# Turning P, and layer 2's Q and K, by VectorE blocks and a block exchange through DRAM

### What is the reference?

```python
x = layernorm(x + attn(x, w_qkv, w_o))            # layer 1
x = layernorm(x + xattn(x, ctx, Wq, Wk, Wv, Wo))  # layer 2
x = layernorm(x + ffn(x))

def attn(x):
    q, k, v = split(x @ w_qkv)
    scores = einsum('bqhgd,bkhd->bhgqk', q, k) * scale
    attn = softmax(scores + bias)                 # causal, 128 keys
    return einsum('bhgqk,bkhd->bqhgd', attn, v) @ w_o

def xattn(x, ctx):
    kv = concat([ctx, x])                         # 256 keys
    q, k, v = rms_norm(x @ Wq), rms_norm(kv @ Wk), kv @ Wv
    return (softmax(q @ k.T * scale) @ v) @ Wo    # per head
```

### What does the change do?

P of both layers, and Q and K of layer 2, are no longer turned by TensorE. VectorE turns the 32x32 blocks within each group of 32 partitions, SyncE writes the result to DRAM in four transfers, one per group of partitions, and reads it back in one, so that the blocks land in the partition group that they belong to. ScalarE and VectorE then make the high and low parts from that SBUF tile, where they read PSUM before. PV of a step runs two steps after its scores, where it was one. The K and V projection, the norm of Q and K and their turn run two steps ahead. The last two steps of layer 2 keep TensorE's turn of P; layer 1's K is still turned by TensorE. SyncE's loop over groups is unrolled, with weight loads placed between the exchanges, and the order of work at the layer boundary is rearranged. The core of the diff:

```diff
+BY_PE = STEPS - 2
...
+        pT = alloc(top, "pT", [P, HPG * 2 * S])
+        PT = alloc(top, "PT", [P, HPG * 2 * S])
+        qkT = alloc(top, "qkT", [P, 4, HPG + 2, 32])
+        QKt = alloc(top, "QKt", [P, 4, HPG + 2, 32])
+        dP = [nc.dram_tensor(f"turned_p{a}", (2, 4, 32, 4, HPG * (a + 1) * 32), F32, kind="Internal").ap() for a in range(2)]
+        dQK = nc.dram_tensor("turned_qk", (2, 4, 32, 4, (HPG + 2) * 32), F32, kind="Internal").ap()
...
+            def send_p(a, g, b):
+
+                s = B * g + b
+                n = HPG * (a + 1) * S
+                sp.wait_ge(dve_tp[a], s + 1)
+                for q in range(4):
+                    sp.dma_start(dP[a][b % 2, :, :, q, :].rearrange("k r c -> r k c"),
+                                 pT[32 * q:32 * q + 32, 0:n].rearrange("r (k c) -> r k c", k=4)).then_inc(p_out[a], 16)
+
+            def fetch_p(a, g, b):
+                s = B * g + b
+                n = HPG * (a + 1) * S
+                need(sp, dve_p[a], (a + 1) * s)
+                if a == 1 and peeled(g) and s == 0:
+                    sp.wait_ge(dve_p[0], STEPS)
+                sp.wait_ge(p_out[a], 64 * (s + 1))
+                sp.dma_start(PT[:, 0:n], dP[a][b % 2].rearrange("k r q c -> (k r) (q c)")).then_inc(p_in[a], 16)
+
+            def send_qk(g, b):
+
+                t2 = B * g + b + 2
+                sp.wait_ge(dve_tq, t2 + 1)
+                sp.wait_ge(dve_tk, t2 + 1)
+                for q in range(4):
+                    sp.dma_start(dQK[b % 2, :, :, q, :].rearrange("k r c -> r k c"),
+                                 qkT[32 * q:32 * q + 32].rearrange("r k n c -> r k (n c)")).then_inc(qk_out, 16)
+
+            def fetch_qk(g, b):
+                t2 = B * g + b + 2
+                need(sp, dve_q[1], t2)
+                need(sp, dve_k[1], t2)
+                sp.wait_ge(qk_out, 64 * (t2 + 1))
+                sp.dma_start(QKt[:, :, :, :].rearrange("p q n c -> p (q n c)"),
+                             dQK[b % 2].rearrange("k r q c -> (k r) (q c)")).then_inc(qk_in, 16)
...
+                if by_dma(a, g, b, 0):
+                    send_p(a, g, b)
+                if a == 1 and live(g, b, 2):
+                    send_qk(g, b)
+                if by_dma(a, g, b, 0):
+                    fetch_p(a, g, b)
+                if a == 1 and live(g, b, 2):
+                    fetch_qk(g, b)
...
-            def turn_q(g, b):
...
-                for h in range(HPG):
-                    mm = pe.transpose(ps[:, B_T, h * S:(h + 1) * S], qraw[:, h * HD:(h + 1) * HD], ident[:, :])
...
                 if live(g, b, 0):
                     scores(a, g, b)
-                if out_first:
+                if tail and live(g, b, -2):
                     project_out(a, g, b)
-                if live(g, b, -1):
-                    turn_probs(a, g, b)
-                if early_kv and a == 0:
-                    project_kv(a, g, b)
-                if q_live(a, g, b):
-                    if a == 0:
-                        project_q(a, g, b)
-                    else:
-                        project_q_heads(g, b)
-                if early_kv and a == 1:
-                    project_kv(a, g, b, 0)
+                if a == 1 and peeled(g) and BY_PE < s <= STEPS:
+                    turn_probs(s - 1)
+                if by_dma(a, g, b, -2):
+                    weigh_values(a, s - 2, b - 2)
+                if a == 1 and live(g, b, 2):
+                    project_kv(1, g, b)
+                    project_q_heads(g, b)
...
+            def high_probs(a, s):
+
+                if by_pe(a, s):
+                    act.wait_ge(pt_done, s - BY_PE + 1)
+                else:
+                    act.wait_ge(p_in[a], 16 * (s + 1))
+                if a == 1 and isinstance(s, int) and s == 0:
+                    act.wait_ge(pv_done[0], STEPS)
+                need(act, pv_done[a], s)
+                for j in range(a + 1):
+                    if by_pe(a, s):
+                        high(PH[j][:, :], ps[:, B_T + j, :]).then_inc(act_p[a], 1)
+                    else:
+                        high(by_q(PH[j][:, :]), turned_p(a, j)).then_inc(act_p[a], 1)
...
+                if by_dma(a, g, b, -1):
+                    high_probs(a, s - 1)
...
+                if a == 1 and live(g, b, 2):
+                    high_new_values(1, s + 2, b + 2)
+                if a == 1 and b == 5 and refill:
+                    split_wkv(w + 1)
+                if a == 1 and live(g, b, 1):
+                    act.wait_ge(qk_in, 16 * (s + 2))
+                    need(act, sc_done[1], s)
+                    if peeled(g) and s == -1:
+                        act.wait_ge(sc_done[0], STEPS)
+                    high(QH[:, (b + 1) % 2, :, 0:S].rearrange("p h (q c) -> p h q c", c=32), QKt[:, :, 0:HPG, :].rearrange("p q h c -> p h q c")).then_inc(act_qh, 1)
+                    high(KHL[:, (b + 1) % 2, 0].rearrange("p (q m) -> p q m", q=4),
+                         QKt[:, :, HPG:HPG + 2, :].rearrange("p q j c -> p q (j c)"), qkw[:, 0:1]).then_inc(act_k[1], 1)
-                if a == 1 and q_live(a, g, b):
...
-                    act.activation(qraw[:, :], ps[:, B_P0, :], ACT.Copy).then_inc(act_qraw, 1)
...
+                if a == 1 and live(g, b, 2):
+                    act.wait_ge(dve_tq, s + 3)
                     need(act, dve_qms, s + 2)
                     for h in range(HPG):
+                        x = act.activation(ps[:, B_T, h * HD:(h + 1) * HD], ps[:, B_P0, h * HD:(h + 1) * HD], ACT.Square,
+                                           accum_out=qss[:, h:h + 1])
...
+            def turn_blocks_p(a, g, b):
+
+                s = B * g + b
+                dve.wait_ge(pool_p[a], s + 1)
+                need(dve, p_out[a], 64 * s)
+                if a == 1 and peeled(g) and s == 0:
+                    dve.wait_ge(p_out[0], 64 * STEPS)
+                n = S * (a + 1)
+                dve.transpose(pT[:, 0:HPG * n].rearrange("p (k m c) -> p k m c", k=4, c=32),
+                              (pr[:, :, 0:S].rearrange("p h (k r) -> p k h r", r=32) if a == 0 else
+                               pr[:, :, :].rearrange("p h (j k r) -> p k (h j) r", j=2, r=32))).then_inc(dve_tp[a], 1)
+
+            def turn_blocks_q(g, b):
+
+                t2 = B * g + b + 2
+                dve.wait_ge(q_done[1], t2 + 1)
+                need(dve, qk_out, 64 * t2)
+                dve.transpose(qkT[:, :, 0:HPG, :], ps[:, B_P0, :].rearrange("p (h k r) -> p k h r", h=HPG, r=32)).then_inc(dve_tq, 1)
+
+            def turn_blocks_k(g, b):
+                dve.wait_ge(pool_k, B * g + b + 3)
+                dve.transpose(qkT[:, :, HPG:HPG + 2, :], kn[:, :, :].rearrange("p j (k r) -> p k j r", r=32)).then_inc(dve_tk, 1)
...
+                if by_dma(a, g, b, -2):
+                    low_outputs(a, s - 2, b - 2)
...
                     inverse_sums(a, s)
+                if a == 0 and live(g, b, 1):
+                    dve.wait_ge(act_k[0], s + 2)
+                    low(KHL[:, (b + 1) % 2, 1, 0:S], ps[:, B_T, 0:S], KHL[:, (b + 1) % 2, 0, 0:S]).then_inc(dve_k[0], 1)
+                if by_dma(a, g, b, -1):
+                    low_probs(a, s - 1)
+                if a == 1 and live(g, b, 2):
+                    low_new_values(1, s + 2, b + 2)
+                if a == 1 and b == 5 and refill:
+                    split_wkv(w + 1)
+                if a == 1 and live(g, b, 1):
+                    dve.wait_ge(act_qh, s + 2)
+                    low(QL[:, (b + 1) % 2, :, 0:S].rearrange("p h (q c) -> p h q c", c=32), QKt[:, :, 0:HPG, :].rearrange("p q h c -> p h q c"),
+                        QH[:, (b + 1) % 2, :, 0:S].rearrange("p h (q c) -> p h q c", c=32)).then_inc(dve_q[1], 1)
+                    dve.wait_ge(act_k[1], s + 2)
+                    keys = [KHL[:, (b + 1) % 2, i].rearrange("p (q m) -> p q m", q=4) for i in range(2)]
+                    dve.scalar_tensor_tensor(out=keys[1], in0=QKt[:, :, HPG:HPG + 2, :].rearrange("p q j c -> p q (j c)"),
+                                             scalar=qkw[:, 0:1], in1=f32(keys[0]), op0=ALU.mult,
+                                             op1=ALU.subtract).then_inc(dve_k[1], 1)
+                if a == 1 and live(g, b, 2):
+                    turn_blocks_q(g, b)
+                if by_dma(a, g, b, 0):
+                    turn_blocks_p(a, g, b)
+                if a == 1 and live(g, b, 2):
+                    dve.wait_ge(act_q[1], s + 3)
+                    need(dve, pool_q, s + 2)
+                    dve.tensor_scalar(qms[:, :], qss[:, :], HD * RMS_EPS, None, ALU.add).then_inc(dve_qms, 1)
+                    turn_blocks_k(g, b)
...
-                    low(QL[:, b % 2, :, 0:S], ps[:, B_T, :].rearrange("p (h n) -> p h n", h=HPG),
-                        QH[:, b % 2, :, 0:S]).then_inc(dve_q[1], 1)
+                if live(g, b, -2) and not sum_early:
+                    residual(a, g, b)
```

(201 more changed lines are left out.)

213 lines of the change are left out of this document (68 added, 145 removed).

### What did one profiled run look like?

One profiled execution on the slowest core, in us unless ns is written; L12 is line 12 of the kernel. 1 busy time (PEld: TensorE's weight loads), 2 busy tenths in 40 slices (PEclk: granted clock), 3 DMA queues, 4 the chain that ended last, 5 costly groups with the idle time before them and its releaser, 6 DMA issues.

```text
span 1532.1 us, 26124 instructions
## 1 busy us (share of the span) xinstructions
PE 1498.2 (98%) x8874; PEld 1309.1 (85%) x8874; DVE 890.3 (58%) x1634; ACT 882.6 (58%) x2945; POOL 550.8 (36%) x898
## 2 busy tenths in 40 slices
PE   8999999999999998999999999999999999999898
PEld 7888888888888887888888888888888888888666
DVE  5666666665666678445554454454544544456877
ACT  5545545455545465766666666666665666665552
POOL 1213222122313144434443444344434444343454
PEclk9999999999999999999999999999999999999999
DMA  5010102020110212001010010010100100003001
GB/s 213 15 63 15 62 14 75 0 75 19 57 49 26 75 42 69 15 1 56 15 41 15 14 55 14 0 55 14 52 2 14 55 14 0 28 1 115 21 0 56
DMA packets 20312, 58.27 MB, mean 38 GB/s; under 512 B 2507, under 2 KB 2507, under 8 KB 18083
## 3 DMA queue, kind: packets, MB, share of 16 engines
q1 hardware_dynamic: 20259, 57.60, 10.6%
HBM read 55.49 MB, written 2.10 MB: 38 GB/s over the span
## 4 chain that ended last, share of the span: by engine, by line
PE 88%; DVE 7%; ACT 1%; issue 1%; DMA 1%; POOL 0%; SPq 0%; POOLq 0%; DVEq 0%; ACTq 0%
PE ps L532 22%; PE ps L446 17%; PE ps L393 11%; PE ps L422 9%; PE ps L517 8%; PE ps L492 6%; PE ps L504 5%; PE ps L485 2%; PE ps L646 2%; PE ps L405 2%; PE ps L466 1%; DVE woL L883 1%; PE ps L487 1%; DMA rawq<-in_wq 1%; PE ps L651 1%
## 5 line engine op out<-in xcount | busy, mean ns | idle before, releaser
L1204 POOL TENSOR_TENSOR pr<-pr,rsum 128x128 f32<-128x128 f32 (+1 forms) x128 | 64.8, 506 | 552.8 <-DVE rsum L951 552.8
L532 PE MATMUL ps<-woH,OH 128*128 128x512 f32 x512 | 201.7, 394 | 8.9 <-DVE woL L883 4.5
L532 PE MATMUL ps<-woL,OH 128*128 128x512 f32 x512 | 200.0, 391 | 0.0
L532 PE MATMUL ps<-woH,OL 128*128 128x512 f32 x512 | 199.8, 390 | 0.0
L681 ACT ACTIVATE PH<-ps 128x512 fp32r<-128x512 f32 x192 | 107.8, 596 | 117.5 <-PE ps L504 117.5
L883 DVE TENSOR_TENSOR OL<-ps,OH 128x512 fp32r<-128x512 f32 x128 | 87.8, 686 | 135.2 <-ACT OH L681 135.2
L1206 POOL TENSOR_SCALAR pr<-pr,rsum 128x128 f32<-128x128 f32 (+1 forms) x384 | 157.6, 426 | 0.0
L746 ACT ACTIVATE pr<-sc_b,nmax 128x128 f32<-128x128 f32 x256 | 99.8, 391 | 87.4 <-DVE nmax L1004 87.4
L446 PE MATMUL ps<-wkH,xH 128*128 128x256 f32 x512 | 150.0, 293 | 0.0
L749 ACT ACTIVATE pr<-ps,nbias,qsc 128x256 f32<-128x256 f32 x256 | 141.3, 573 | 7.2 <-DVE nbias L1012 7.2
L446 PE MATMUL ps<-wkH,xL 128*128 128x256 f32 x512 | 144.7, 283 | 0.0
(11 more groups left out here) (162 smaller groups left out, 4396.2 us busy)
## 6 DMA issues: line engine op xcount, KB each, us to landing
rawq<-in_wq SPq DMA_DIRECT2D x64, 256.0 KB, 5.8
rawko<-in_wo SPq DMA_DIRECT2D x16, 1024.0 KB, 5.2
rawko<-in_wkv SPq DMA_DIRECT2D x16, 512.0 KB, 3.3
acc<-in_xT SPq DMA_DIRECT2D x8, 256.0 KB, 5.9
bias<-in_bias SPq DMA_DIRECT2D x8, 256.0 KB, 2.6
acc<-in_x SPq DMA_DIRECT2D x1, 2048.0 KB, 7.9
rawc<-in_cT SPq DMA_DIRECT2D x8, 256.0 KB, 2.8
out<-acc SPq DMA_DIRECT2D x8, 256.0 KB, 2.0
```

The lines of the kernel that those rows point to most:

```text
L532: mm = pe.matmul(ps[:, B_Y, :], l, r, start=h == 0 and i == 0, stop=h == HPG - 1 and i == 2)
```

### How fast was the old version?

| | before |
|---|---|
| median of 3 runs | 1534.68 us |
| span of the profiled execution | 1532.1 us |
| TensorE matmul busy | 1498.2 us (98%) |
| VectorE busy | 890.3 us (58%) |
| ScalarE busy | 882.6 us (58%) |
| GpSimd busy | 550.8 us (36%) |
| moved by DMA | 58.27 MB, mean 38 GB/s |
| chain that ended last | TensorE 88%, VectorE 7% |

### What was expected?

TensorE was taken to bound both layers before, VectorE and ScalarE layer 2 afterwards. TensorE alone would allow 1371 us; plus 55 given back in layer 2 and 14 for lateness and the layer boundary: 1440 us, between 1385 and 1515.

### Faster or slower?

Change in run time: +7.1%.

The kernel takes 1642.64 us (median of 4 runs, 1639.88 to 1647.93) against 1534.14 us for the kernel before in the same session: ratio 1.0712, interval 1.0698 to 1.0727, so 108 us slower. The profiled execution has a span of 1638.2 us.

A forecast was written before the change was run, and what follows sets the result against it.

The forecast's parts named there:

- it has about six microseconds before ScalarE wants it, so it is nearly hidden: P's round trip through DRAM: about six microseconds available before ScalarE wants P, so almost none of the trip costs time.
- 14 us set aside for lateness and the layer boundary: Whole kernel: some 14 us added to the forecast for late arrivals of P and for the layer boundary.
- two transfers of 3.3 us: P's round trip through DRAM: two transfers of 512 KB at 3.3 us each, by the nearest profile row.
- a way to a slower kernel: Layer 2: P's transfers queue behind Q and K's, every step waits, 14.2 us instead of 12.9, about 1585 us; slower 0.14.
- 33 us of gain in layer 1: Layer 1: four P turns leave TensorE per step, at about 0.13 us each, 33 us in all.
- 11.3 to 12.2 us for a layer-2 step: Layer 2: estimated step with VectorE and ScalarE working in order; about 0.9 us a step, 55 us, given back.
- 2.1 estimated: Layer 2, VectorE: turning 1792 elements a step takes 2.1 us, from the reduction's 1.21 us for 1024.
- VectorE and ScalarE hand work to and fro as the bound: Layer 2: these two engines become the new bound, giving back about 0.9 us a step, 55 us.
- 2.05 us a step: Layer 2, TensorE: turns of P, Q and K that leave; 131 us over 64 steps, less a few.
- 12.9 us: Layer 2: length of a step before the change, of which VectorE is busy for 6.3 us.
- the 10.85 us that TensorE was to need: Layer 2: TensorE's need per step after the turns leave, against 8.4 us for VectorE.

### Why was the prediction wrong?

The forecast was 1440 us, faster; the kernel took 1642.64 us, slower than 1534.14 us before.

**Main cause.** In layer 2 the turned blocks of P, and of Q and K, go through DRAM, and ScalarE awaits them at a place in its list that VectorE's next turn depends on. The round trip is therefore inside the loop of the step: 7.6 us for P plus 6.2 us of ScalarE and VectorE work is 13.8 us, and 9.2 + 4.5 us for Q and K the same, where a step took 12.59 us before. The two are tied together: SyncE sends Q and K behind P's four sends, so 1.2 of the 9.2 us pass before their first send. With neither landing awaited, and all work and traffic kept, the kernel took 1501.05 us, 142 us less; with only P's landing not awaited 1603.51 us, with only that of Q and K not awaited 1639.91 us. So neither landing alone explains the loss.

**The step that failed:** "it has about six microseconds before ScalarE wants it, so it is nearly hidden", with 14 us set aside for lateness and the layer boundary together. Two terms were mis-sized and one was missing. The trip was put at two transfers of 3.3 us; it takes 7.6 us: the last of four sends is issued some 1.3 us after the first (they need 0.44 us each), lands 2.3 us later, and the read of 512 KB takes 3.8 us. The time before ScalarE wants P is what is left of an unhindered step after the 6.2 us of work, an estimate: with no landing awaited the mean step was 11.86 us and the commonest 10.9, which leaves 5.7 or 4.7 us, not six. By this estimate P comes 1.9 to 2.9 us late in a step; the step was measured 2.1 us longer with the waits (13.98 us) than without them. Missing was the trip of Q and K, 9.2 us, whose write and read alternate with P's in SyncE's order. The prediction did name a way to a slower kernel: P's write and read behind those of Q and K in one queue, every layer-2 step waiting for them, 14.2 us a step and 1585 us in all. It had the wait and nearly the step, but the order the other way round (P's sends go first here), it counted 33 us of gain in layer 1 that did not come, and it was held for the unlikely case. The check that was left out is to close the loop: lay the whole trip behind the turn and ask whether the sum is longer than the step.

**What held, in part by luck: the step without the waits.** The forecast counted 11.3 to 12.2 us for a layer-2 step bound by VectorE and ScalarE alone; with no landing awaited it measured 11.86 us. The turns measured 1.20, 0.70 and 0.44 us, 2.34 in all against 2.1 estimated. That VectorE and ScalarE hand work to and fro as the bound is borne out for the commonest step: without the waits the chain that ended last runs through these two alone from one step's bias (1042.07 us) to the next (1052.92 us). But that step takes 10.9 us, less than forecast. The mean is raised by the weight splits, which the forecast did not name: they take two steps in eight to about 12.3 and 15.9 us, where no step took more than 13.5 before. TensorE, too, was near its limit then, busy for 289 of 300 us, so the mean does not show what VectorE and ScalarE would need by themselves.

**What TensorE gave up was over-counted.** The forecast took busy time, 2.05 us a step, from the groups. The chain that ended last of the kernel before, where TensorE is the path, shows the time that each set of turns takes on it (start us, us, what):

```profile
1010.22 0.87 PE ps L504 x8
...
1017.97 0.44 PE ps L405 x4
1018.40 0.22 PE ps L466 x2
```

That is 0.87 + 0.44 + 0.22 = 1.53 us a step, 98 us over 64 steps and not 131: a short matmul's interval overlaps its neighbours' (eight turns of 273 ns each pass in 0.87 us), so a group's busy time holds time that other groups share. The step itself was read as 12.9 us, 400 us over 31 turns of P, where the distances give 12.59. So the 10.85 us that TensorE was to need came out too low: 12.59 - 1.53 is 11.06 us, an estimate.

**Layer 1 gained nothing** (567.7 us before, 571.0 after), against 33 us forecast. By the distances of the maximum's ends its ordinary steps went from 9.04 to 8.72 us (medians), but in one step of eight the output weights are split, and it went from about 9.8 to between 10.2 and 10.9 us; and the last seven distances grew from 57 to 70 us. Which part of the new order at the layer's end costs this was not tried, nor what makes the way to layer 2's first step 10 us longer.

**The clock is unlikely to have made it.** TensorE's granted clock fell from 1.00 to 0.93 in 1000 to 1300 us, where the engine has gaps. That is a mean of stretches at the full level, 2.4 GHz, and of some at half of it. It stood at 0.98 and 0.99 in layer 2 when the landings were not awaited: there the gaps went and the clock came back. A slower TensorE can hardly have set the step: it stood idle for 38 of those 300 us, and only 8% of the chain that ended last was its work. What the lower clock costs by itself was not measured.

**Another order took back most of the loss.** With P split after Q and K, K turned before P, and the exchange of Q and K sent first, the same operations took 1539.53 us, 103 us less, which is level with the kernel before and no gain over it. The Trainium skill, DMA: Bandwidth & Descriptors, section Rules for kernel authors, advises to issue a transfer early, compute, and wait on its semaphore late; the 103 us between the two orders agree.

### What carries over to other kernels?

When work goes from the bounding engine to a path with a transfer in it, add the trip (issue of all parts, landing of the write, landing of the read) to the in-order work from its landing to the next turn; if the sum exceeds the step, expect that sum as the new step, as here, where no engine looked full. Look for parallel loops of like length before blaming one, and open all of them in one experiment: here P's landing alone was worth 39 us and that of Q and K alone nothing clear of the scatter, but both together 142 us. Ask, too, what waits in the queue that issues: the sends of Q and K stood behind P's. Place the wait for a landing as late in each engine's list as its consumer allows, and what feeds the longest trip as early.

### What did the hardware show that was not expected?

Issuing is not free on SyncE's queue: four sends of 128 KB took 1.76 us to issue, 0.44 us each, though all 16 DMA engines stood at 53% mean share. Small transfers land faster than large ones, but by far less than their size: the page of the kernel after gives 1.8 us for writes of 64 KB, 2.0 us for 96 KB and 2.3 us for 128 KB, and 3.8 us for the read of 512 KB.

VectorE and GpSimd slow each other when VectorE reads two SBUF tiles and GpSimd reads SBUF: GpSimd's scaling of P had a longest instruction of 542 ns before and of 1441 ns after, at nearly the same median. Lines of it, before and then after:

```profile
L1206 POOL TENSOR_SCALAR pr<-pr,rsum x384: 362/477/542, 28.3 to 1420.8; 128x128 f32<-128x128 f32 x96, 128x256 f32<-128x256 f32 x96
```

```profile
L1290 POOL TENSOR_SCALAR pr<-pr,rsum x384: 367/481/1441, 27.3 to 1524.0; 128x128 f32<-128x128 f32 x96, 128x256 f32<-128x256 f32 x96
```

After the change VectorE's split of P reads two SBUF tiles, where one was PSUM before. The Trainium skill, SBUF — State Buffer, section Who interferes with whom, says that a VectorE instruction with two SBUF inputs contends with a GpSimd instruction that reads SBUF; the trace agrees. Of the 128x256 scalings after the change, the 143 with no VectorE instruction beside them took 479 to 488 ns, and the 13 beside a split with one operand in PSUM (that of V) 476 to 481 ns; the 24 that lay mostly beside the split of P took 1034 ns in the mean, and the 11 beside the split of Q 811 ns. The split of P in turn took 760 ns in the mean where GpSimd worked beside it and 689 ns where it did not. What this costs the kernel was not measured.
